# Contracting the zeroing matmul and b2's bias row over all partitions in a graph-and-attention block

**Trace summary.** One profiled execution on the slowest core, in us unless ns is written; L12 is line 12 of the kernel. 1 busy time (PEld: TensorE's weight loads), 2 busy tenths in 40 slices (PEclk: granted clock), 3 DMA queues, 4 the chain that ended last, 5 costly groups with the idle time before them and its releaser, 6 DMA issues.

```text
span 508.6 us, 9887 instructions
## 1 busy us (share of the span) xinstructions
PE 470.0 (92%) x3564; PEld 358.0 (70%) x3564; DVE 324.8 (64%) x749; ACT 250.3 (49%) x524; POOL 166.1 (33%) x176
## 2 busy tenths in 40 slices
PE   1989999999999998999999997999999879989892
PEld 1768567886765676666999984679998768956641
DVE  4766698747999846754655358634333675439687
ACT  4787354147712354254344755424346477724454
POOL 1369243111095003033326880003323023304403
PEclk9999999999999989999999999999999959989998
DMA  8700102202020002002100001000000394000014
GB/s 241 210 3 18 66 0 85 84 1 84 0 85 0 2 3 84 0 14 79 77 0 0 1 6 57 1 0 1 0 6 0 124 411 210 1 0 2 1 54 148
DMA packets 5246, 27.44 MB, mean 54 GB/s; under 512 B 1036, under 2 KB 1161, under 8 KB 3544
## 3 DMA queue, kind: packets, MB, share of 16 engines
q1 hardware_dynamic: 5208, 26.92, 15.4%
HBM read 24.36 MB, written 2.56 MB: 53 GB/s over the span
## 4 chain that ended last, share of the span: by engine, by line
PE 75%; DVE 14%; ACT 5%; issue 3%; POOL 1%; DMA 1%; SPq 0%; DVEq 0%; ACTq 0%
PE ps L459 46%; PE ps L631 17%; PE ps L448 4%; PE ps L725 3%; PE ps L524 2%; PE ps L534 1%; PE ps L445 1%; DVE r L1665 1%; DVE late L1168 1%; DVE r L1167 1%; DVE r L1677 1%; POOL late L1718 1%; DVE ohs L1158 1%; DVE r L1655 1%; DMA x<-in_x 1%
## 5 line engine op out<-in xcount | busy, mean ns | idle before, releaser
L459 PE MATMUL ps<-r,wslot 128*128 128x250 f16 x840 | 98.1, 277 | 4.4 <-DVE r L1167 4.3
L459 PEld LDWEIGHTS ps<-r,wslot 128*128 128x128 f16 x840 | 83.0, 100 | 16.8 <-DVE r L1167 5.8
L631 PE MATMUL ps<-late,r 125*128 (+1 forms) x800 | 87.1, 269 | 0.9 <-DVE r L1387 0.9
L1726 POOL TENSOR_TENSOR wslot<-stage,wslot 128x512 f16<-128x512 f32 x32 | 39.5, 1266 | 139.6 <-ACT wslot L777 139.6
L631 PEld LDWEIGHTS ps<-late,r 125*128 125x128 f16 x800 | 77.4, 97 | 10.8 <-issue 1.6
L459 PE MATMUL ps<-wslot,r 128*125 128x512 f16 x300 | 69.4, 381 | 0.0
L459 PE MATMUL ps<-wslot,late 128*125 128x512 f16 x240 | 54.9, 380 | 3.1 <-DVE late L1459 2.7
L459 PEld LDWEIGHTS ps<-wslot,r 128*125 128x125 f16 (+1 forms) x300 | 39.3, 136 | 22.4 <-issue 2.3
L1754 POOL TENSOR_TENSOR late<-ohs,late 128x250 f16<-128x250 f32 x40 | 25.6, 651 | 88.8 <-ACT late L953 88.8
L459 PE MATMUL ps<-late,wslot 128*128 (+1 forms) x480 | 51.7, 269 | 0.0
L459 PEld LDWEIGHTS ps<-late,wslot 128*128 128x128 f16 x480 | 46.5, 97 | 5.3 <-issue 0.8
(11 more groups left out here) (183 smaller groups left out, 732.3 us busy)
## 6 DMA issues: line engine op xcount, KB each, us to landing
late<-in_tv SPq DMA_DIRECT2D x2, 4096.0 KB, 17.3
x<-in_x SPq DMA_DIRECT2D x5, 448.0 KB
out<-r SPq DMA_DIRECT2D x10, 224.0 KB
stage<-in_w_up SPq DMA_DIRECT2D x2, 1024.0 KB, 5.5
stage<-in_w_down SPq DMA_DIRECT2D x2, 1024.0 KB, 5.3
stage<-in_w_lin SPq DMA_DIRECT2D x1, 1024.0 KB, 6.4
stage<-in_w_k SPq DMA_DIRECT2D x1, 1024.0 KB, 4.8
stage<-in_w_q SPq DMA_DIRECT2D x1, 1024.0 KB, 4.7
```

Source lines behind the costliest of these rows:

```text
L459: last = nc.tensor.matmul(out, stat_(hs, b), mov(hm, b), start=start and n == 0, stop=stop and n == 3 * blocks - 1)
L631: last = nc.tensor.matmul(bank("t", m), u_nat[layer][:, p, h, m * 128:(m + 1) * 128], counts(h)[:, chunk], start=(start and h == 0 and p = ...
L1726: last = nc.gpsimd.tensor_tensor(wslot[:, i % SLOTS, 1, k, :], stage[:, k * D:(k + 1) * D], wslot[:, i % SLOTS, 0, k, :], ALU.subtract)
```

**Old kernel.**

| what | value |
|---|---|
| time, median of 3 runs | 511.06 us (510.05 to 512.14) |
| the profiled execution's own time | 510.37 us |
| its span in the profile | 508.6 us |
| TensorE matmuls busy | 470.0 us (92%) |
| TensorE weight loads busy | 358.0 us (70%) |
| VectorE busy | 324.8 us (64%) |
| ScalarE busy | 250.3 us (49%) |
| GpSimd busy | 166.1 us (33%) |
| mean granted TensorE clock | 0.975 |
| zeroing matmuls (L445) | 25, between 67.9 and 222.9 us |
| b2 row matmuls (L752) | 10, between 481.3 and 498.0 us |

**Reference program.**

```python
agg = jax.ops.segment_sum(x[src], dst, num_segments=n)     # 41250 edges, 1250 nodes
h = x + agg
...
b2m = b2 + g @ tv_b2                                       # one row of 512
out = jnp.einsum('bsf,bdf->bsd', h, W2m) + b2m[:, None, :]
```

**Change tried.** The zeroing matmul takes all 125 partitions of a tile of zeros and of the iota tile, in place of partition 0. b2's row takes all 128 partitions of the constant tile and of the pair tile, in place of 33; the pair tile holds zeros except in partitions 0 and 32. The memsets of GpSimd that fill `zeros`, `b2_ones` and `b2_pair` cover the larger tiles by the same lines as before. The number of columns of each matmul and the number of instructions stay.

```diff
-        b2_ones = ohs[0:2 * LOW_ROW, OHS - 128:OHS]
+        b2_ones = ohs[:, OHS - 128:OHS]
...
-        zeros = sb("zeros", [1, 128], F16)
+        zeros = sb("zeros", [P, 128], F16)
...
-        b2_pair, b2_high = (ctx16[0:2 * LOW_ROW, h].rearrange("p k n -> p (k n)") for h in range(2))
+        b2_pair = ctx16[:, 0].rearrange("p k n -> p (k n)")
+        b2_high = ctx16[0:2 * LOW_ROW, 1].rearrange("p k n -> p (k n)")
...
-                nc.tensor.matmul(ps[:, 6 + slot, 0:WK], zeros[:, :], iota_mem[0:1, 0:WK], start=True, stop=False)
+                nc.tensor.matmul(ps[:, 6 + slot, 0:WK], zeros[:, :], iota_mem[:, 0:WK], start=True, stop=False)
...
-                    bias=lambda c: nc.tensor.matmul(bank("n", c)[0:P, :], b2_ones[0:LOW_ROW + 1, 0:P], b2_pair[0:LOW_ROW + 1, :],
+                    bias=lambda c: nc.tensor.matmul(bank("n", c)[0:P, :], b2_ones[:, 0:P], b2_pair[:, :],
                                                     start=True, stop=False))
```

**Outcome.** Change in run time: -0.39%.

| | before | after |
|---|---|---|
| median (16 executions each) | 510.29 us | 508.55 us |
| lowest to highest | 509.10 to 512.16 us | 505.18 to 510.23 us |
| time of the profiled execution; its span | 510.37; 508.6 us | 507.89; 506.1 us |
| PE busy; mean granted clock | 470.0 us; 0.975 | 465.9 us; 0.979 |

The ratio after to before is 0.9961 (95% interval 0.9945 to 0.9977), about 2.0 us of 510.3: faster, but by 0.39% where 1% was forecast. The time of 508.55 us lies inside the forecast range of 503.5 to 509.3 us, but the change brought 2.0 us of the 5.1 that were summed up.

The account below looks back on a forecast made before the run. TensorE, busy 40.00 of 40.00 us from 60 to 100 us, was taken to set the pace where the change acts. 4.2 us from windows and about 0.9 from b2's row: 511.1 - 5.1 = 506.0 us, range 503.5 to 509.3.

Parts of the forecast that it names:

- the 5.1 that were summed up: Whole kernel: 4.2 us from the 25 windows plus about 0.9 us from b2's row, together about 5.1 us.
- few rows cost time because of the switch of height: Around zeroing matmul and b2's row: TensorE seems to drain where heights differ, losing 0.2 us per window, 0.23 us per b2 row.
- the matmuls themselves keep their length: Zeroing matmul: streams 500 columns in any case, so its 0.38 us, that of a 128-row matmul, should not change.
- The wider memsets: Memsets of more partitions: claimed to cost nothing, as partitions work in parallel.
- 4.2 of 5.0 us of the 25 windows would reach the end: Window stages: 25 windows x 0.2 = 5.0 us, of which 4.2 us were taken as gain.
- The discount for VectorE: Window stages: 4.2 us taken of 5.0, since some stretches wait for VectorE.
- register reads and VectorE might cost the gain: Windows: reading sixteen offsets causes the gap before each zeroing matmul, VectorE swallows the rest as waits; time unchanged at 510.5 us.
- b2's row, 0.9 us from the first four tiles: Ten b2 rows: only the first four tiles count, about 0.9 us; afterwards VectorE, busy 9.86 of 10.00 us, sets the pace.

**Why the prediction was right about the loss and wrong about what would reach the end.**

The main cause of the outcome: the change takes about 0.2 us off TensorE's path in each of 25 windows (a window is one zeroing matmul and the 15 short count matmuls behind it), but in 16 of them another path sets the end. TensorE's sequencer, which issues its instructions, loads sixteen offsets into registers (1.1 us) and then does 15 register operations, so the last count matmul can't come earlier than about 3 us after the start of the load. In six windows the sequencer reaches the load too late for that; in ten it waits until VectorE has written the offsets or the one-hots. With the load and the register operations taken out of both kernels, the same change of rows was worth 5.7 us (507.77 to 502.08 us; 3.7 to 4.6 between executions of about the same mean clock) in place of 2.0 us.

**That few rows cost time because of the switch of height: right.** The forecast put 0.09 and 0.11 us on the two sides of the zeroing matmul, 0.09 and 0.14 us on those of b2's row. After the change all four distances between starts are 0.21 to 0.22 us. With 65 rows in the zeroing matmul the loss is gone as with 125, and with 64 rows around b2's row it is whole, as with 33. The Trainium skill, page "TensorEngine Tiling (Array Packing)", section Key Properties, says that a change of the tiling mode drains TensorE. Its section Available Configurations lists row modes of 128, 64 and 32 rows. The traces agree with both in that the loss of 0.09 to 0.14 us a side is there with 1, 33 and 64 rows and gone with 65, though no single matmul was run at both 64 and 65.

**That the matmuls themselves keep their length: right for the zeroing matmul.** It takes 0.38 us on 1, 65 or 125 partitions. The record of b2's row went from 0.43 us on 33 partitions to 0.38 on 128; the profile models the ends of matmuls, so the distances between starts are what is counted here. The wider memsets cost next to nothing, as forecast: 194, 198 and 518 ns became 206, 205 and 525.

**That 4.2 of 5.0 us of the 25 windows would reach the end: wrong, and this is the step that failed.** With the zeroing matmul changed alone, the stretches up to the first count matmul shrank by 4.48 us in sum and those behind it grew by 3.41; with the one wait that is in both sums counted once, 1.2 us were left. Only seven windows, all among products of 512 columns, kept their 0.2 us nearly whole. Before the change the sequencer reached the load 2.6 to 3.5 us ahead of the zeroing matmul there. The six windows among products of 250 columns lost 1.12 us: the sequencer reached the load 2.0 us ahead and needed 3.0 us, with the offsets long ready. Before the change such a window had 0.31 us of zeroing and 0.90 of counts in the chain, after it 0.21 and 1.00. The premise that failed is that TensorE, busy 40.00 out of 40.00 us in this stretch, sets the pace and every time between two starts counts. Count matmuls drawn 0.20 us long, with starts 0.13 us apart for want of instructions, look like a full engine. Already before the change they started 54 ns or more apart on average in 13 of 25 windows, instead of 34.

**The discount for VectorE: the right engine, mis-sized.** The forecast took 0.8 us off because some stretches wait for VectorE. In ten windows the sequencer started on the load, or on the register operations, 0.04 us after VectorE had written the offsets or the one-hots, and these ten lost 2.0 of the 3.4 us. VectorE also paces the middle of the window stages, where a lead simply passes through (0.45 us at 122 us and 0.46 at 162 us).

**That register reads and VectorE might cost the gain: half seen.** The forecast's way to the other side blamed the read of sixteen offsets for the gap ahead of the zeroing matmul. That gap closed from 0.31 to 0.22 us. The read acts one step later, on the matmuls behind: moved one product earlier in the six windows among the short products, with the same instructions, it made the kernel 503.83 us beside 510.17 for before. That VectorE turns the rest into new waits holds for the ten windows above.

**b2's row, 0.9 us from the first four tiles: right, 1.0 us.** In the chain the stretch from the first bias matmul to the end of the fourth tile went from 7.26 to 6.26 us (481.29 to 488.55, then 479.91 to 486.17). From there VectorE has 9.79 of 10.00 us busy and PE only 6.39, so the later six bring nothing.

**The sum.** 1.2 us of the windows and 1.0 us of b2's row are 2.2 us; measured are 2.0. Changed alone, the two parts measured 0.39% (0.13 to 0.66) and 0.33% (0.07 to 0.58) faster. Together that is more than the 0.39% of the whole change, but the intervals are too wide to tell.

**What to carry to other kernels.**

A small matmul between large ones is worth widening to more than 64 partitions, padded with zeros, where the data is at hand: here the zeroing matmul took 0.38 us at any height, and 0.09 to 0.11 us went on each side of it. Before the gain is counted, look at the starts, not the busy share: if small matmuls follow each other at the pace of the sequencer's register operations, TensorE is being fed, and time given to it is lost again. A register load wants to stand as many instructions ahead of its use as the semaphores allow, above all behind short matmuls; where it starts right behind the engine that writes its data, as in ten windows here, that engine's work has to come earlier instead, which was not tried.

**What the runs showed of the hardware that was not expected.**

- The sequencer's lead over TensorE is one of instructions more than of time. In the kernel before, 13 of the 25 loads start when 17 matmuls are still to start ahead of the zeroing matmul: that is 2.0 us where these have 250 columns, and 2.9 to 3.5 us among those of 512. No load starts earlier than that; the other twelve start later. Moving the load 12 matmuls earlier saved 0.6 to 0.7 us in five of six windows and 0.4 in the sixth, with no instruction removed.
- Before the change the weight load of the zeroing matmul begins together with its matmul (both at 95.7 us), after it ahead of it (95.1 and 95.2 us). The Trainium skill, page "TensorE: Matmul & The Clock Gate", section The mechanism, says that a weight load is pulled ahead of running matmuls when it goes to other row groups or to the background weight buffer. Around these matmuls that is seen only where the height stays the same.
- One short stretch of lower clock is as large as the effect measured. In the changed kernel the granted clock fell to half in the middle of a product:

```profile
162.00:164.00 2.00, 1.94 (x16) 1.49 (x16) 1.97 (x5) 0.00 (x0) 0.53 (x1) 1.00 0.00 0
164.00:166.00 2.00, 2.00 (x8) 1.14 (x8) 1.97 (x4) 1.17 (x3) 1.34 (x1) 0.62 0.00 0
166.00:168.00 2.00, 2.00 (x7) 1.09 (x6) 1.46 (x4) 0.00 (x0) 0.00 (x0) 0.53 0.00 0
```

  After a granted 1.00 (2.4 GHz), 0.50 is 1.2 GHz; two-us means of 0.62 and 0.53 mix the two. PE had been busy 1.94 of 2.00 us before. The twelve matmuls of that product took 4.42 us in the chain, beside 2.62 in the next. Where such stretches fall differs between executions: over the 16 of the changed kernel the mean clock went from 0.985 at 505.18 us to 0.972 at 510.23 us. The ends of a single pair of profiles can't show 2 us; equal stretches of two traces can.
